# Gated delta stage of a two-block tower: new places for items in the engines' queues, and a fused gate polynomial

### Which function is being tuned?

```python
q = l2norm(silu(h @ Wq)); k = l2norm(silu(h @ Wk)); v = silu(h @ Wv)      # 8 heads of 128
beta = sigmoid(h @ Wb)
alpha = exp(-exp(A_log) * softplus(h @ Wa + dt_bias))
def step(S, t):
    S = S * alpha_t
    delta = (v_t - k_t @ S) * beta_t
    S = S + outer(k_t, delta)
    return S, (q_t @ S) * scale
o = rms_norm(o) * o_norm_w * silu(h @ Wg)
x = x + o @ Wo
x = x + square(relu(rms_norm(x) @ W_fc)) @ W_proj
```

### Which lines change?

Five things. The lists of PE, ScalarE, VectorE and the DMA queue are put in another order: the remainder of the gate weights behind the first solution, the values of tile 1 behind the first deltas with the gates of tile 0 in their place, the last decay ahead of the second tile's levels, the blocks of tile 3 ahead of the rows of tile 2, other splits of the row solutions, the down product of tile 2 ahead of the last turned outputs. The series for the logarithm in the gate is evaluated as (g + 1/n) * t3 in one operation a step, where it was a product and an addition. PE begins with 16 transposes of the identity into a bank of `tri` that is not in use. The last residual addition moves behind the squared hidden. The order of bank uses in `tri` follows.

```diff
--- before.py
+++ after.py
@@ -911,6 +911,7 @@
     N32 = 32
     KEPT = 3
     EXPERTS_AHEAD = 2
+    WARM = 16
     K_, Q_, V_, G_ = range(4)
     last = NT - 1
     with ExitStack() as ctx:
@@ -1024,11 +1025,10 @@
             yield from pair("qT", last)
             yield from level(0)[1:]
             yield from pair("PW", 0)
+            yield from pair("decay", last)
             yield ("a32", 1)
             yield from pair("kT", last)
-            yield ("b32", 1)
-            yield from pair("decay", last)
-            yield from level(1)[2:]
+            yield from level(1)[1:]
             yield from keys(last)[3 * G:]
             for t in range(1, NT):
                 yield from pair("qS", t)
@@ -1143,8 +1143,8 @@
             for k, (to, name) in enumerate(((wo, "Wo"), (wfc, "Wfc"), (wproj, "Wproj"))):
                 sp.dma_start(to[:, :, :], w[name].rearrange("(c p) n -> p c n", p=P)).then_inc(late_in[k], 16)
             place_rows(1)
+            fetch_blocks(3)
             place_rows(2)
-            fetch_blocks(3)
             place_rows(3)
             sp.wait_ge(r_done, last)
             for k in range(G):
@@ -1283,12 +1283,15 @@
                 values_free(t)
                 project(V_, t, Vs)
 
-            def gates(t):
+            def gates_free(t):
                 if t > 0:
                     act.wait_ge(og_done, t)
                 else:
                     for k in range(G):
                         of_tri(("qT", 2, k))[1].wait_full(act, ("qT", 2, k))
+
+            def gates(t):
+                gates_free(t)
                 project(G_, t, Gs)
 
             def output_turned(t):
@@ -1386,23 +1389,27 @@
             query(3)
             decay(2)
             values(0)
-            gates(0)
             level_a32(0)
             turn("qT", 3)
             level_b32(0)
+            gates_free(0)
+            project(G_, 0, Gs, (0,))
             level_a64(0)
+            project(G_, 0, Gs, (1,))
             level_b64(0)
 
             deltas(0)
+            values_free(1)
+            project(V_, 1, Vs, (0,))
+            decay_rates(3)
+            project(V_, 1, Vs, (1,))
             square_output(0)
-            values(1)
-            decay_rates(3)
+            decay(3)
             level_a32(1)
             turn("kT", 3)
             level_b32(1)
             level_a64(1)
             level_b64(1)
-            decay(3)
             gates(1)
             act.wait_ge(late_in[0], 16)
             act.wait_ge(masks_in, 2 * 16)
@@ -1412,9 +1419,9 @@
                 state_read(t)
                 deltas(t)
                 if t < last:
-                    square_output(t)
                     values_free(t + 1)
                     project(V_, t + 1, Vs, (0,))
+                    square_output(t)
                 mid_turned(t - 1)
                 if t < last:
                     project(V_, t + 1, Vs, (1,))
@@ -1475,13 +1482,13 @@
                 after(dve.reciprocal(t2[:, :, :], t2[:, :, :]))
                 after(dve.tensor_tensor(t2[:, :, :], t2[:, :, :], ex[:, :, GH:], ALU.mult))
                 after(dve.tensor_tensor(t3[:, :, :], t2[:, :, :], t2[:, :, :], ALU.mult))
-                after(dve.tensor_scalar(g[:, :, :], t3[:, :, :], 1.0 / 17, 1.0 / 15, ALU.mult, ALU.add))
-                for n in (13, 11, 9, 7, 5, 3, 1):
-                    after(dve.tensor_tensor(g[:, :, :], g[:, :, :], t3[:, :, :], ALU.mult))
-                    after(dve.tensor_scalar(g[:, :, :], g[:, :, :], 1.0 / n, None, ALU.add))
-                    if n == 5:
-                        meanwhile()
-                after(dve.tensor_tensor(g[:, :, :], g[:, :, :], t2[:, :, :], ALU.mult))
+                after(dve.tensor_scalar(g[:, :, :], t3[:, :, :], 1.0 / 17, None, ALU.mult))
+                for n in (15, 13, 11, 9, 7, 5, 3):
+                    after(dve.scalar_tensor_tensor(out=g[:, :, :], in0=g[:, :, :], scalar=1.0 / n, in1=t3[:, :, :],
+                                                   op0=ALU.add, op1=ALU.mult))
+                meanwhile()
+                after(dve.scalar_tensor_tensor(out=g[:, :, :], in0=g[:, :, :], scalar=1.0, in1=t2[:, :, :],
+                                               op0=ALU.add, op1=ALU.mult))
                 after(dve.scalar_tensor_tensor(out=g[:, :, :], in0=g[:, :, :], scalar=2.0, in1=t1[:, :, :],
                                                op0=ALU.mult, op1=ALU.add))
                 dve.wait_ge(expa_done, 1)
@@ -1618,7 +1625,7 @@
                                                    in1=Gs[:, h, :], op0=ALU.mult, op1=ALU.mult)
                 ins.then_inc(og_done, 1)
 
-            def middle(t):
+            def middle(t, meanwhile=lambda: None):
                 fb[0].wait_full(dve, ("wo", t))
                 dve.tensor_tensor(X2[:, :], front[:, 0, 0:D], Xn[:, t, :], ALU.add).then_inc(fb[0].free, 1)
                 fb[0].wait_emptied(dve, ("wo", t))
@@ -1673,23 +1681,24 @@
             after(dve.tensor_scalar(minus_eg[:, :, :], eg[:, 0, :, :], -1.0, None, ALU.mult))
             reduce_square(Q_, 1)
             cut_rest(dve, V_, 3)
+            start_rows(0)
+            solve_rows(0, 0, 5)
             reduce_square(K_, 2)
-            start_rows(0)
-            solve_rows(0, 0, 4)
+            solve_rows(0, 5, 9)
             scale_keys(2)
             reduce_square(Q_, 2)
-            solve_rows(0, 4, 12)
+            solve_rows(0, 9, 12)
             decayed_products(1)
+            solve_rows(0, 12, LAST_ROW)
             cut_rest(dve, G_, 4)
-            solve_rows(0, 12, LAST_ROW)
             reduce_square(K_, 3)
             reduce_square(Q_, 3)
+            start_rows(1)
             decayed_products(2)
-            start_rows(1)
-            solve_rows(1, 0, 5)
+            solve_rows(1, 0, 3)
             turn_blocks(0)
             scaled_values(0)
-            solve_rows(1, 5, LAST_ROW)
+            solve_rows(1, 3, LAST_ROW)
 
             next_state(0)
             outputs(0)
@@ -1697,43 +1706,38 @@
             output_sums(0)
             start_rows(2)
             solve_rows(2, 0, 4)
-            turn_blocks(1)
             scaled_values(1)
             gated(0)
-            solve_rows(2, 4, 16)
+            turn_blocks(1)
+            solve_rows(2, 4, 22)
             decayed_products(3)
 
             for t in range(1, NT):
                 residues(t)
                 if t == 1:
-                    solve_rows(2, 16, LAST_ROW)
+                    solve_rows(2, 22, LAST_ROW)
                 if t == 2:
                     solve_rows(3, 18, LAST_ROW)
                 middle(t - 1)
                 if t < last:
                     next_state(t)
                 outputs(t)
+                output_sums(t)
                 if t < last:
                     turn_blocks(t + 1)
-                output_sums(t)
                 if t == 1:
                     start_rows(3)
-                    solve_rows(3, 0, 6)
-                if t < last:
-                    squared_hidden(t - 1)
-                    gated(t)
-                else:
-                    gated(t)
-                    squared_hidden(t - 1)
+                    solve_rows(3, 0, 4)
+                squared_hidden(t - 1)
+                gated(t)
                 if t < last:
                     scaled_values(t + 1)
+                row(t - 1)
                 if t == 1:
-                    solve_rows(3, 6, 18)
-                row(t - 1)
+                    solve_rows(3, 4, 18)
             dve.wait_ge(row_done, last)
             residual_norm.vector(dve, 0, resid)
-            middle(last)
-            squared_hidden(last)
+            middle(last, lambda: squared_hidden(last))
             row(last)
             dve.wait_ge(row_done, NT)
             residual_norm.vector(dve, 1, resid)
@@ -1933,6 +1937,8 @@
                                    stop=(f == FF // P - 1))
                 mm.then_inc(fb[0].full, 1)
 
+            for i in range(WARM):
+                pe.transpose(tri[:, 3, 0:P], ident[:, :], ident[:, :])
             for c in range(ND):
                 for j in range(NT):
                     pe.wait_ge(rn_done, j + 1)
@@ -1974,23 +1980,25 @@
             decays(2)
             key_products(2)
             project(V_, 0)
-            project(G_, 0)
             level_a32(0)
             queries_turned(3)
-            project(V_, 1, (0,))
+            project(G_, 0, (0,))
             level_b32(0)
-            project(V_, 1, (1,))
+            project(G_, 0, (1,))
             level_a64(0)
             level_b64(0)
 
             deltas(0)
+            project(V_, 1, (0,))
             state_steps(0)
             from_deltas(0)
-            project(G_, 1)
+            project(V_, 1, (1,))
+            decays(3)
             level_a32(1)
             keys_turned(3)
+            project(G_, 1, (0,))
             level_b32(1)
-            decays(3)
+            project(G_, 1, (1,))
             level_a64(1)
             level_b64(1)
```

(4 more changed lines are left out.)

### Where does the old version spend its time?

How to read it: one execution, slowest core, us unless ns; L and a number is a source line. 1 busy time by engine, 2 the same in 40 slices (tenths; PEclk the granted TensorE clock), 3 DMA queues, 4 the chain that set the end, 5 groups by cost and what they waited for, 6 DMA issues and landing times. The chain is left out here.

```text
span 619.5 us, 7656 instructions; the slowest of 8 cores (610.2 to 619.5 us)
## 1 busy us (share of the span) xinstructions
PE 497.4 (80%) x2802; PEld 366.0 (59%) x2802; DVE 332.6 (54%) x786; ACT 263.4 (43%) x452; POOL 184.2 (30%) x118
## 2 busy tenths in 40 slices
PE   7636881887639999677967989778699999998977
PEld 4312220235528676465945979566488888897842
DVE  0974565234567578877856662461855435442430
ACT  1423539461044887256430434214545445531032
POOL 3472670966023211010010010163844541101410
PEclk9955657559557989788986999897799999999999
DMA  4686000000150102540020002004439112000000
GB/s 116 183 199 204 2 2 0 1 2 0 20 177 1 43 1 52 152 121 1 7 55 1 8 11 89 5 2 136 147 109 345 64 51 60 2 1 0 1 1 34
DMA packets 37671, 37.27 MB, mean 60 GB/s; under 512 B 21959, under 2 KB 28658, under 8 KB 37634
## 3 DMA queue, kind: packets, MB, share of 16 engines
q1 hardware_dynamic: 37266, 36.20, 20.3%
q10 hardware_dynamic: 368, 0.59, 0.3%
HBM read 31.11 MB, written 5.24 MB: 59 GB/s over the span
## 5 line engine op out<-in xcount | busy, mean ns | idle before, releaser
L674 DVE TENSOR_REDUCE maxima<-scores 128x2 f32<-128x1024 f32 x32 | 37.7, 1217 | 36.2 <-PE scores L726 36.2
L615 ACT ACTIVATE probs<-scoresT 128x512 f32<-128x512 f32 x64 | 34.9, 595 | 46.2 <-PE scoresT L751 45.9
L751 PE MATMUL scoresT<-qstack,kstack 49*128 49x512 f32 x64 | 29.3, 695 | 28.5 <-ACT probs L615 18.7
L1164 POOL TENSOR_TENSOR ro<-osum,minus_half 128x8 f32<-128x8 f32 x4 | 6.5, 1636 | 139.2 <-DVE osum L1609 139.2
L2277 DVE SCALAR_TENSOR_TENSOR pre<-m_ups,b,up 128x512 f32<-128x512 f32 (+1 forms) x27 | 20.1, 746 | 46.5 <-ACT up L2188 46.2
L2188 ACT ACTIVATE up<-m_ups,b 128x512 f32<-128x512 f32 (+1 forms) x27 | 18.5, 685 | 52.3 <-PE m_ups L2351 52.3
L751 PEld LDWEIGHTS scoresT<-qstack,kstack 49*128 49x128 f32 x64 | 12.8, 278 | 46.7 <-ACT probs L615 29.2
L2345 PE MATMUL m_ups<-m_XT_hi,vg_hi 128*128 128x512 f32 (+1 forms) x60 | 26.1, 435 | 7.7 <-DVE pre L2277 6.5
L726 PE MATMUL scores<-kstack,qstack 48*128 48x512 f32 x64 | 22.4, 674 | 11.2 <-DVE maxima L674 4.9
L1545 DVE TENSOR_TENSOR ytmp<-yrow,mblk 128x60 f32<-128x60 f32 (+24 forms) x124 | 26.2, 212 | 8.8 <-DMA mblk<-g_blocks 4.5
L1546 DVE TENSOR_TENSOR yrow<-yrow,ytmp 128x60 f32<-128x60 f32 (+24 forms) x124 | 26.2, 211 | 4.4 <-DVE ytmp L1545 0.2
(11 more groups left out here) (376 smaller groups left out, 1377.7 us busy)
## 6 DMA issues: line engine op xcount, KB each, us to landing
qkvg<-in_w SPq DMA_DIRECT2D x9, 704.0 KB, 7.2
w<-in_w2a SPq DMA_DIRECT2D x9, 256.0 KB
staged<-qk_hi SPq DMA_DIRECT2D x8, 256.0 KB, 5.3
mblk<-g_blocks SPq DMA_DIRECT2D x16, 128.0 KB, 2.8
room<-in_fwd SPq DMA_DIRECT2D x1, 2048.0 KB, 11.0
inv<-in_inv SPq DMA_DIRECT2D x1, 2048.0 KB, 16.0
staged<-qk_lo SPq DMA_DIRECT2D x4, 256.0 KB, 5.4
room<-in_Wk SPq DMA_DIRECT2D x1, 1024.0 KB, 12.9
```

Of the source, the lines that this page charges most:

```text
L615: act.activation(probs[:, n % RING, i, :], scoresT[:, i % 2, :], ACT.Exp, scale=0.25)\
L674: dve.tensor_reduce(maxima[:, t, 2 * p:2 * p + 2], scores[:, 2 * (u % 2):2 * (u % 2) + 2, :], AXX, ALU.max).then_inc(score_free, 1)
L751: pe.matmul(scoresT[:, i % 2, :], kstack[rows, p, t * P:(t + 1) * P], qstack[rows, p, :], start=True, stop=True).then_inc(scoreT_full, 1)
```

### How long did it take before?

| | |
|---|---|
| time, median of 3 | 621.35 us (619.76 to 621.99) |
| profiled execution | 621.35 us, span of the slowest core 619.5 us (cores 610.2 to 619.5) |
| busy share PE, VectorE, ScalarE, GpSimd | 80%, 54%, 43%, 30% |
| the stage: first VectorE operation, first operation of the next stage's PE | 173.64 us, 419.63 us |
| granted PE clock, 175 to 195 us | 0.50 |
| granted PE clock, 322 to 342 us (PE busy 12.79 of 20 us) | 0.66 |
| granted PE clock, 342 to 400 us (PE busy 52.01 of 58 us) | 0.97 |
| VectorE busy, 300 to 322 us and 322 to 342 us | 13.62 and 12.91 us |
| `solve_rows`, all tiles | 124 x 212 ns and 124 x 211 ns; 4.5 us of wait for `mblk` |

### Did it help?

Faster: a run takes 2.7% less time than it did.

| | before | changed |
|---|---|---|
| time of the slowest core | 621.27 us | 604.3 us (ratio times 621.27) |
| ratio, 95% interval | 1 | 0.9727 (0.9693 to 0.976) |
| profiled execution, its time | 621.35 us | 603.38 us |
| spans of the cores | 610.2 to 619.5 us | 592.4 to 600.8 us |

The ratio is taken from undisturbed executions; in two of the four of the changed kernel one die was disturbed, so their plain median (616.23 us) says nothing about the change.

The account below looks back on a forecast made before the run. No engine was taken as full: PE and VectorE wait for one another, bound by places in in-order queues. Savings 12.7 + 3 + 4.5 = 20.2 us, less about 1 for collisions: 621.35 - 19 = 602 us, range 595 to 610.

Parts of the forecast that it names:

- the largest term: First turn of the loop: VectorE rows ahead of squared hidden and last addition; 47.2 us to 34.5, saving 12.7.
- twelve rows of the last tile: First turn: twelve rows moved behind, still delaying the next residues by about 2 us; the rival case says fourteen rows.
- The turned blocks: Before the loop: the second token tile's turned blocks stand behind values and gating, giving back 1.22 + 2.18 us.
- The early fetch of the last tile's blocks: First turn: fetching the fourth block earlier, named with the moved rows, no separate size, within the 12.7 us saving.
- The second turn: Loop: second turn, 32.6 us with the same PE work as the first; no change to it was booked.
- the 2 us of late residues: First turn: moved rows still delay the next residues by about 2 us, counted within the expected 34.5 us.
- new collisions: Whole sum: about 1 us taken off the 20.2 us saving.
- Before the loop: Stretch ahead of the loop: PE's 5.67 us wait ends about 4 us sooner, part given back; net 3 us.
- The 1 us booked for the opening: Opening: 1 of the net 3 us; polynomial's dropped operations have slack, 16 transposes may raise the clock before 195 us.
- The end of the loop: Third tile's down product fills a 3.33 us wait, output product about 4 us earlier; last residual addition another 0.5.

### Why was the prediction right, and which step of it missed?

**The total.** Forecast was 602 us in a range of 595 to 610, with 0.94 on faster; measured 604.3. The mechanism of the largest term was right: items in VectorE's in-order list, with PE waiting behind them. Below, a turn is one pass of the loop, from state product to state product, and its time is the median over the eight cores.

**The main cause** is the order of VectorE's list in the first turn of the loop: that turn fell from 47.1 to 34.0 us, 13.1 of the 18.5 us that the stage lost. The forecast was 12.7 us (47.2 to 34.5). With the last tile's rows put back ahead of the squared hidden and of the turn's last addition, the turn took 43.1 us and the kernel 611.1 us, 9.1 and 6.8 us more: PE stood 6.39 us for that addition, because the bank that it frees is the one the gate projection needs. Six rows of the third tile, solved before the loop instead of in the turn, made 2.8 us more: with them put back too, 45.9 us. (The prediction speaks once of twelve rows of the last tile moved behind that addition and once of fourteen; the diff moves fourteen.)

**What is left of the first turn** is 1.2 us (45.9 to 47.1), and it is a net figure. The turned blocks, which PE needs for the next tile's level `a32`, moved behind the output sums, and this alone cost 2.6 us (34.0 against 31.4 us with the old order). So other items must have gained about 3.8 us (an estimate: 1.2 + 2.6, if the pieces add up). One candidate is in the traces: ScalarE now copies the next tile's values ahead of the output squares, and PE's wait for them fell from 3.06 to 0.86 us. The prediction doesn't mention that wait, and no run put that order back.

**The early fetch of the last tile's blocks** was named in the prediction as a part of the gain. Where it was tried it was worth nothing: with the fetch alone put back the ratio was 0.9737 against 0.9727, and with rows and fetch both put back the first turn took 43.1 us, as with the rows alone. VectorE waited 2.0 to 3.1 us for the blocks in these two runs, but the squared hidden behind them would have waited for ScalarE anyway, and the one wait took up the other. The kernel before had shown 4.5 us of this wait. A part of that came from the third tile's rows ending late: with these rows put back as well the wait was 3.6 to 4.4 us. Whether the early fetch is also worth nothing there was not run.

**The second turn is the step that missed.** It stood in the sum at its old 32.6 us and took 35.0 (+2.2). The prediction did see that the leftover rows of the last tile delay the next residues by about 2 us, but booked this inside the first turn. The residues started 3.22 us after the state product, not 1.26 (343.26 to 344.52 before), and the second turn paid. With six of those rows left out, that turn fell from 34.85 to 33.3 us at full clock. The 0.7 us still above 32.6 fits the waits of PE: 1.73 us for the turned blocks, which the old order did not have, less the 1.1 us by which the wait for the values fell here (1.98 to 0.86). This last step is read from the waits and was not run alone: with the turned blocks put back ahead of the sums PE still waited 1.6 to 2.8 us for them in the second turn, then for the rows of the last tile to arrive.

**The first turn came out near the forecast 34.5 by luck.** The forecast was the old second turn plus the 2 us of late residues, which did not fall into this turn. What kept it above 32.6 us was the turned blocks standing behind the output sums, which the prediction named only before the loop. With only that order undone the turn took 31.4 us on all eight cores and the kernel 602.4 us. On four cores the wait of 1.75 us was all it cost (33.20 us, granted clock 1.00); on the other four the clock over the turn was 0.95 and it took 34.84 us.

**Why the total was still close.** The second turn's 2.2 us look like the whole of the 2.3 us between 602 and 604.3, but this is chance. The sum had 1 us for new collisions, the other pieces of the stage came out 0.5 us better in all (13.1, 2.3 and 5.3 us against 12.7, 3 and 4.5), and of the stage's 18.5 us only 17.0 reached the end of the kernel.

**Before the loop** 3 us were forecast, 2.3 came. The first tile's level came 4.0 us sooner, as forecast. The second tile's level came at the same 106.1 us as before: PE waited 7.51 us there for the turned blocks, which now stand behind the values and the gating (1.23 + 2.18 us of VectorE, so most of the 4; this order was not run by itself). The gain came behind that level: PE's wait of 2.68 us for the last decay, on all eight cores before, is on none after. From the second tile's level to the loop took 15.4 to 18.4 us before (median 16.7) and 13.2 to 14.6 after (median 13.5). That the decay alone makes this was not run either. The 1 us booked for the opening is not shown: with the 16 transposes taken out and the old polynomial back the ratio was 0.9748 against 0.9727, 1.3 us with overlapping intervals. The traces speak against a gain by the polynomial: VectorE finished the gate 0.9 us sooner (from 23.6 to 22.7 us after the stage's start), but PE read it at 27.6 and 27.5 us: it had its own queue to work off.

**The end of the loop** was forecast at 4 + 0.5 us and gave 4.3 + 1.0. The down product moved into a wait of 3.33 us. The last residual addition, which before took 2.99 us beside a GpSimd operation, no longer stood ahead of the squared hidden; a multiply-and-sum ahead of both took 3.25 us instead of 1.18 and took most of that gain back.

**What is left open.** The stage lost 18.5 us and the kernel 17.0. From the end of the stage to the end of the kernel the median core took 200.1 us before and 201.8 after, with nothing changed there; single cores lay between 198.6 and 202.9 in all runs. No run explains these 1.7 us.

### What carries over to other kernels?

Take a loop turn that is longer than its neighbours with the same work as a price tag: the surplus here was 14.6 us, and 9.1 us of it came back by moving small in-order items behind the operation that frees a shared bank. Then follow the moved items to where they land, as the next turn paid for them (1.7 of its 2.2 us). A wait in the profile is worth its length only if the next item in that engine's list would have been ready: 2.0 to 3.1 us of waiting for a transfer were worth nothing here.

### What did the runs show of the hardware?

**The same short waits of PE cost clock on some cores and not on others.** In the first turn of the changed kernel PE had two waits, 0.86 and 1.75 us, and on four of the eight cores half clock followed. The 32 products of the hidden layer took 5.47 us there (granted clock 0.66 from 312 to 317 us), and 3.84 us in the next turn at full clock:

```profile
306.70 0.41 PE L1750 MATMUL g_front<-ident,X 128*128 128x128 f32 x2 [0.86 <-ACT qkvg L1195]
...
310.26 0.69 PE L1809 MATMUL g_tri<-T,room 32*32 32x32 f32 x32 [1.75 <-DVE T L1565]
310.88 5.47 PE L1925 MATMUL g_front<-MT,wfc 128*128 128x128 f32 x32
...
347.37 3.84 PE L1925 MATMUL g_front<-MT,wfc 128*128 128x128 f32 x32
```

The other four cores kept 1.00 through the same turn, and three of them had 0.95 in the next one, which then took 36.5 us. With the turned blocks early, which takes the 1.75 us wait out, no core fell in the first turn. But the same two waits of 0.86 and 1.75 us in a second turn, in the two runs with the last tile's rows put back in front, cost no core anything (33.3 us and 1.00 on 16 of 16). So the waits alone don't decide it, and what else does is not shown.

**Transposes ahead of time did not keep the clock up.** Stretches of the changed kernel on core 6, busy times of PE, its weight loads, VectorE, ScalarE and GpSimd, then granted PE clock, DMA share, GB/s:

```profile
175.00:180.00 5.00, 1.73 (x8) 0.95 (x8) 4.09 (x6) 2.29 (x5) 0.87 (x1) 0.84 0.94 287
180.00:185.00 5.00, 4.09 (x14) 3.55 (x14) 4.28 (x7) 2.06 (x4) 0.00 (x0) 0.50 0.55 202
185.00:190.00 5.00, 4.78 (x16) 3.67 (x16) 2.23 (x12) 2.07 (x4) 0.00 (x0) 0.50 0.00 0
```

The transposes (171.1 to 174.8 us) were followed by a granted clock of 0.84 in the next stretch, where the kernel before shows none (0.50 from 175 to 195 us). But PE then idled 1.60 and 2.80 us, and it was at half again for the projections that followed. Over all runs, the 16-column products that follow ran in 2.3 us or less, so at full clock for most of their way, on 23 of 64 cores with the transposes and on 6 of 16 without: the same share. On the cores with these short products the first key product came 28.4 to 28.9 us after the stage's start, on the others at 29.8 to 31.3.

**VectorE beside GpSimd.** A multiply-and-sum of 128x256 that took 0.43 us elsewhere took 3.25 us, and a residual addition that took 0.41 us took 1.75; each ended 0.3 us after a GpSimd subtraction of 3.16 us did. Between them two products with one operand in PSUM took their usual 0.69 us, the second wholly beside a GpSimd subtraction. VectorE, and then GpSimd:

```profile
387.26 3.25 DVE L1633 CUSTOM_DVE_ANT_0 ytmp<-X 128x256 f32<-128x256 f32 x1 [0.19 <-DVE X L1630]
...
392.68 0.69 DVE L1644 TENSOR_TENSOR hT<-g_front,Ue 128x512 f32<-128x512 f32 x1 [1.09 <-ACT Ue L1348]
393.51 1.75 DVE L1639 TENSOR_TENSOR resid<-resid,X 128x256 f32<-128x256 f32 x1
```

```profile
387.08 3.16 POOL L863 TENSOR_TENSOR vg_lo<-qkvg,vg_hi 128x1408 fp32r<-128x1408 f32 x1
...
391.81 3.16 POOL L863 TENSOR_TENSOR vg_lo<-qkvg,vg_hi 128x1408 fp32r<-128x1408 f32 x1
```

The Trainium skill's page "SBUF — State Buffer", section "SBUF: two separate sides", says that the port pair which the two engines share is locked for a whole instruction, and that a VectorE operation with two SBUF inputs takes it against a GpSimd operation that reads SBUF. The trace agrees in all three VectorE lines: the two slowed operations have both inputs in SBUF (3.25 and 1.75 us), and the one that reads an input from PSUM was not held up (0.69 us).
